# Routing tables ahead of the last dense units, half of the one-hots on ScalarE, and a ring of sixteen raw expert weights

## The chip, the cores and the metric

The kernel runs on one core of one Trainium2 chip. The metric is the device time in microseconds of one execution, the median of several runs. A core has TensorE (PE in the profile), VectorE (DVE), ScalarE (ACT), GpSimd (POOL), SyncE (SP, here only a queue that issues DMAs), and 16 DMA engines that all queues share. The engines run their own instruction streams and meet at semaphores.

## The reference

```python
x = x + long_conv(ctx, ctx, layernorm(x))       # state-space convolution, 16 heads
x = x + moe0(layernorm(x))                      # 16 experts, top 6, plus a shared one: computed dense
x = x + wkv(layernorm(x), ctx)                  # weighted running average over 128 time steps
x = x + moe1(layernorm(x))                      # below
def moe1(inp):                                  # 1024 tokens of 256
    h = w_norm * inp * rsqrt(mean(inp * inp) + eps)
    probs = softmax(h @ w_router)               # 32 experts
    w_topk, sel = top_k(probs, 4)
    pos = number of the token in its expert's queue
    buf[expert, pos] = h[token]                 # pos < 128, the rest is dropped
    y = (silu(buf @ w_gate) * (buf @ w_up)) @ w_down       # per expert, 256 -> 176 -> 256
    out = sum of y[expert, pos] * w_topk
    shared = sigmoid(h @ w_shared_gate) * ((silu(h @ sw_gate) * (h @ sw_up)) @ sw_down)
    return inp + out + shared
```

All in fp32. The kernel multiplies in a rounded fp32 type, so it splits an operand in a rounded high part and a rest, and adds three products.

## The kernel before

**Stages.** The first block computes the convolution. The second block holds all the rest. Its spine are 62 dense units of 128 hidden columns by half of the tokens (512): units 0 to 49 are the first mixture, 50 to 61 the shared expert of the last one (50 to 55 for the first half of the tokens, 56 to 61 for the second). A unit n is gate_up(n) (12 matmuls of 128x512, lines 1457 to 1482), silu_step(n) on ScalarE, hidden(n) on VectorE (times the up part), round_hidden(n) on ScalarE (high part), hidden_rest(n) on VectorE (rest), and down(n) (12 matmuls of 128x256, line 1498). round_chunk(n) rounds the unit's weights out of WRAW, a ring of four; load_low(n) on GpSimd's queue reads their rests from HBM.

**Between the units**, in an order that is written out by hand for each engine, stand the steps of the running average and of the routing. The running average works on two column tiles for each half of the tokens, called 0, 1 and 2, 3: steps_out, gap_parts, raised, factors (powers) and reciprocal on ScalarE; gaps, excess, weights_sum, denominator, numerator, correction and quotient on VectorE; differences and tokens_out on TensorE. Then add_pairs(1), the statistics, d_input(1) and d_normal(1) give the normalized rows of the second half; d_features(1) transposes them, router(1) computes the logits, logits_out and softmax_powers are ScalarE's part.

**Routing tables.** On VectorE largest(h), choose(h) and select(h) pick the four experts of half h (lines 1206 to 1241); queue_counts on TensorE counts per tile and expert; positions() gives each choice its place; one_hots(k) builds for choice k a one-hot of 128x1024 (line 1273) and its values; tables(k) on TensorE multiplies them, and tables_out() writes for each expert the list of rows (SRC), of destinations (DST) and of weights (WS) and raises tables_ok. All of it lies among units 56 to 61; tables_out() comes behind hidden_rest(61).

**Experts.** After tables_ok GpSimd issues ten gathers (each 128 rows of one expert from HBM, line 733; GR = 8 buffers, so from the ninth on a gather waits for a transpose), then in turn gather(j + 10) and scatter(j) (line 739). For expert j TensorE runs rows_t(j + 1), hidden_t(j - 2), expert_gate_up(j) and expert_down(j - 2) (lines 1586, 1608, 1599, 1621). ScalarE runs result_out, hidden_out, round_rows, expert_silu and round_weights(j + 2), VectorE the rests and expert_hidden. result_out(j) writes one of four Y buffers and waits until scatter(j - 4) has landed. Raw up and gate weights are in W1_1, four experts deep, loaded in pairs by SP (line 676) as soon as the rests of the pair two back are done; the down weights come four experts at a time (line 670). At the end the scattered rows are read back, one read per choice, and added to X.

## Time and profile before

| | us |
|---|---|
| median of 3 runs | 529.97 (525.37 to 530.13) |
| profiled execution, its own time | 528.53 |
| span of it, first to last instruction | 526.5 |
| TensorE busy | 428.1 (81%) |
| VectorE busy | 355.8 (68%) |
| ScalarE busy | 251.7 (48%) |
| GpSimd busy | 217.4 (41%) |
| DMA moved | 105.83 MB, mean 201 GB/s |

Times inside the kernel are counted from the first instruction. The share of busy time is a mean over stages with different limits; what a step is worth is read from the stage it stands in.

### The profile page before, as it was taken

To read this page: it belongs to the slowest core of one execution; us is meant where nothing else is said; L and a number is where in the kernel's file an instruction comes from. 1 tells how busy PE (TensorE), PEld (TensorE's weight loads), DVE (VectorE), ACT (ScalarE), POOL (GpSimd) and SP (SyncE) were. 2 spreads that over 40 slices of the span, in tenths; PEclk is the share of its full clock that TensorE was granted. 3 is DMA by queue.
4 is the path that set the end of the run, shared out by engine and by line. 5 is a ranking of instruction groups with operands and counts; after the bars stand their busy time and mean duration, and the time that the engine had idled before them with its cause. 6 is when DMAs were issued, how large, how long until landed. Compare 5 with 4: busy or idle time off the path is not lost.

```text
span 526.5 us, 7093 instructions
## 1 busy us (share of the span) xinstructions
PE 428.1 (81%) x2284; PEld 358.4 (68%) x2284; DVE 355.8 (68%) x616; ACT 251.7 (48%) x453; POOL 217.4 (41%) x211
## 2 busy tenths in 40 slices
PE   0799818999999999999999999546896898987800
PEld 0444418887888888887888888445795887776700
DVE  4799983647878755647887738895976566555344
ACT  1301025535545446588755629653422567776600
POOL 3399721023422340435354350003002777775443
PEclk9999955999999999999999999856999699999955
DMA  8870010299999997796998854218002579999392
GB/s 295 286 301 0 1 41 20 75 377 331 308 376 291 310 327 222 207 240 187 293 253 240 256 173 123 88 52 246 3 1 72 156 233 301 287 283 281 106 319 80
DMA packets 43884, 105.83 MB, mean 201 GB/s; under 512 B 6066, under 2 KB 13371, under 8 KB 43016
## 3 DMA queue, kind: packets, MB, share of 16 engines
q1 hardware_dynamic: 34584, 82.52, 49.0%
q0 software_dynamic: 8400, 22.67, 14.4%
q8 instruction: 18, 0.29, 0.2%
q10 hardware_dynamic: 864, 0.19, 0.2%
q14 instruction: 18, 0.15, 0.1%
HBM read 82.90 MB, written 22.74 MB: 201 GB/s over the span
## 4 chain that ended last, share of the span: by engine, by line
PE 47%; DVE 13%; DMA 10%; ACT 6%; issue 6%; SPq 2%; POOL 2%; DVEq 0%; ACTq 0%; POOLq 0%
PE PS L1479 23%; PE PS L1498 13%; DMA y_rows<-AREA,DST 7%; PE PS L1599 3%; PE PS L1621 2%; DVE HLO L1038 1%; DVE X L1442 1%; PE PS L1508 1%; ACT HHI L813 1%; DMA MIX<-cw_rows 1%; DVE HF L1031 1%; DMA ROWS<-y_rows 1%; POOL AREA L733 1%; PE PS L1559 1%; DVE ROWS L167 1%
## 5 line engine op out<-in xcount | busy, mean ns | idle before, releaser
L1038 DVE TENSOR_TENSOR HLO<-HF,HHI 128x512 fp32r<-128x512 f32 x62 | 66.7, 1078 | 66.2 <-ACT HHI L813 65.0
L722 POOL TENSOR_TENSOR MIX<-SGF,MIX 128x512 f32<-128x512 f32 x44 | 59.5, 1352 | 107.8 <-ACT SGF L807 79.1
L1479 PE MATMUL PS<-XHI,WHI 128*128 128x512 f32 x248 | 98.8, 399 | 1.2 <-DVE WLO L1053 1.2
L1479 PE MATMUL PS<-XLO,WHI 128*128 128x512 f32 x248 | 98.1, 396 | 0.0
L1479 PE MATMUL PS<-XHI,WLO 128*128 128x512 f32 x248 | 97.5, 393 | 0.0
L807 ACT ACTIVATE SGF<-PS 128x512 f32<-128x512 f32 x62 | 36.9, 597 | 106.6 <-PE PS L1479 106.5
L1498 PE MATMUL PS<-WHI,HHI 128*128 128x256 f32 x248 | 72.4, 292 | 3.6 <-DVE HLO L1038 3.5
L1498 PE MATMUL PS<-WLO,HHI 128*128 128x256 f32 x248 | 70.8, 285 | 0.0
L1498 PE MATMUL PS<-WHI,HLO 128*128 128x256 f32 x248 | 70.8, 285 | 0.0
L733 POOL DMA_INDIRECT AREA<-xn_rows,SRC x32 | 35.5, 1110 | 49.5 <-DVEq L1285 40.1
L1479 PEld LDWEIGHTS PS<-XHI,WHI 128*128 128x128 f32 x248 | 47.6, 192 | 9.9 <-DVE WLO L1053 1.4
L1479 PEld LDWEIGHTS PS<-XHI,WLO 128*128 128x128 f32 x248 | 47.2, 190 | 10.4
L1498 PEld LDWEIGHTS PS<-WHI,HHI 128*128 128x128 f32 x248 | 48.0, 194 | 8.6 <-DVE HLO L1038 6.6
L1479 PEld LDWEIGHTS PS<-XLO,WHI 128*128 128x128 f32 x248 | 47.5, 192 | 7.8
L792 ACT ACTIVATE WHI<-WRAW 128x768 fp32r<-128x768 f32 x62 | 51.7, 837 | 1.8 <-DMA WRAW<-in_wall 1.8
L1498 PEld LDWEIGHTS PS<-WLO,HHI 128*128 128x128 f32 x248 | 48.2, 194 | 1.6
L1498 PEld LDWEIGHTS PS<-WHI,HLO 128*128 128x128 f32 x248 | 48.0, 194 | 0.0
L813 ACT ACTIVATE HHI<-HF 128x512 fp32r<-128x512 f32 x62 | 38.7, 625 | 13.8 <-DVE HF L1031 13.6
L715 POOL DMA_DIRECT2D WLO<-low_parts x37 | 21.1, 570 | 57.0 <-PE PS L1498 55.9
L1621 PE MATMUL PS<-MIX,AT 88*128 88x256 f32 x128 | 33.8, 386 | 11.2 <-ACT AT L881 11.2
L739 POOL DMA_INDIRECT y_rows<-AREA,DST x32 | 33.8, 1055 | 19.6 <-ACT AREA L909 13.3
L1290 DVE TENSOR_TENSOR WLO<-W,WHI 128x704 fp32r<-128x704 f32 x32 | 28.6, 894 | 13.2 <-ACT WHI L893 13.1
(207 smaller groups left out, 799.0 us busy)
## 6 DMA issues: line engine op xcount, KB each, us to landing
WRAW<-in_wall SPq DMA_DIRECT2D x62, 384.0 KB, 4.8
WLO<-low_parts POOLq DMA_DIRECT2D x37, 384.0 KB, 4.9
W<-in_w SPq DMA_DIRECT2D x16, 704.0 KB, 5.8
low_parts<-WLO SPq DMA_DIRECT2D x25, 384.0 KB, 4.6
MIX<-in_w SPq DMA_DIRECT2D x8, 704.0 KB
y_rows<-ZR SPq DMA_DIRECT2D x16, 256.0 KB, 8.7
MIX<-cw_rows SPq DMA_DIRECT2D x16, 256.0 KB, 5.2
ROWS<-y_rows SPq DMA_DIRECT2D x3, 1024.0 KB, 5.8
```

The lines of the kernel that those rows point to most:

```text
L715: nc.gpsimd.dma_start(WLO[:, n % WLR, :], low_dram[source(n)]).then_inc(low_in[n % WLR], 16)
L722: nc.gpsimd.tensor_tensor(SGW[:, n % 2, :], SGF[:, n % 2, :], CWB[:, x % CWR, :], ALU.mult).then_inc(f_weighted, 1)
L733: nc.gpsimd.indirect_dma_start(XG[:, j % GR, :], None, xn_dram, bass.IndirectOffsetOnAxis(ap=SRC[:, j:j + 1], axis=0)).then_inc(gathered[j ...
L739: nc.gpsimd.indirect_dma_start(y_dram, bass.IndirectOffsetOnAxis(ap=DST[:, j:j + 1], axis=0), Y[:, j % RING, :], None, bounds_check=K1 * N ...
L792: nc.scalar.activation(WHI[:, n % WCH, :], WRAW[:, n % RAW, :], ACT.Copy).then_inc(w_rounded, 1)
L807: nc.scalar.activation(SGF[:, n % 2, :], PS[:, b_gate + n % 2, :], ACT.Silu).then_inc(f_silu, 1)
L813: nc.scalar.activation(HHI[:, n % 3, :], HF[:, n % 2, :], ACT.Copy).then_inc(f_hhi, 1)
L1038: nc.vector.tensor_tensor(HLO[:, n % 3, :], HF[:, n % 2, :], HHI[:, n % 3, :].bitcast(F32), ALU.subtract).then_inc(f_hlo, 1)
L1290: nc.vector.tensor_tensor(expert_part(WLO, e), W1_1[:, e % WR, :, :], expert_part(WHI, e).bitcast(F32), ALU.subtract).then_inc(w_lo, 1)
L1479: last = nc.tensor.matmul(PS[:, bank, :], low(w, n)[:, col:col + P], a[:, k, half(h), :].rearrange("p b t -> p (b t)"), start=(m == 0), st ...
L1498: last = nc.tensor.matmul(out_, a[:, n % 3, t * P:(t + 1) * P], low(w, n)[:, KT * 2 * P:], start=(c == 0 and t % 2 == 0 and m == 0), stop= ...
L1621: last = nc.tensor.matmul(PS[:, b_dn + j % 2, 0:C], AT[:, j % 2, k, :], W2_1[:, j % WR2, k, :], start=(k == 0), stop=(k == 1))
```

## The change

Four things are changed.

- The running average of the second half of the tokens (tiles 2 and 3) is reordered on ScalarE and VectorE: the powers and reciprocals stand ahead of round_chunk(54) and (55), and choose(0) and select(0) leave this place.
- The routing is rewritten and reordered: choose(0) stands behind d_normal(1), select(0) behind largest(1), select(1) ahead of hidden(56). positions() has five operations instead of ten, select two more of half size. one_hots is split in picks(k) and the one-hot itself; those of choices 0 and 2 are built on ScalarE as Relu(1 - (k - i)^2), eight Squares and one Relu. tables(0) to (3) stand ahead of down(58), and tables_out() ahead of hidden(59).
- Raw up and gate weights have a ring of eight pairs: two in W1_1, four in ROWS (free after the router), two in WRAW (free after the last chunks are rounded). Pairs 2 to 7 are loaded during the routing and the last units, the other eight in the expert part. Semaphores of the ring take over from those of TRAW.
- round_weights(0) and (1) and their rests stand some units earlier.

```diff
 WCH = 5
 WLR = 6
...
+
+        def up_landed(g):
+
+            return 16 * (g // RAWP + 1 + (g % RAWP >= RAWP - NSC))
...
+            OHD = AREA[:, 6 * UB:6 * UB + NB * P].rearrange("p (i t) -> p i t", i=NB)
...
+            def raw_pair(g):
+
+                q = g % RAWP
+                if q < WR // 2:
+                    return W1_1[:, 2 * q:2 * q + 2, :, :]
+                if q < RAWP - 2:
+                    o = (2 * q - WR) * KT * 2 * F
+                    return ROWS[:, o:o + 2 * KT * 2 * F].rearrange("p (r k f) -> p r k f", r=2, k=KT)
+                o = 2 * (RAWP - 1 - q)
+                return WRAW[:, o:o + 2, 0:KT * 2 * F].rearrange("p r (k f) -> p r k f", k=KT)
+
+            def raw_expert(e):
+
+                return raw_pair(e // 2)[:, e % 2, :, :]
...
@@ -670,12 +692,25 @@
                     sp.dma_start(W2_1[:, s4:s4 + 4, :, :],
                                  w2_1[:, 4 * q:4 * q + 4, :, :]).then_inc(ring_w2[s4 // 4], 16)
 
-                for g in range(WR // 2, E1 // 2):
-                    sp.wait_ge(w_lo, 2 * g - WR + 2)
-                    s2 = 2 * g % WR
-                    sp.dma_start(W1_1[:, s2:s2 + 2, :, :], w1_1[:, 2 * g:2 * g + 2, :, :]).then_inc(ring_w1[s2 // 2], 16)
-                    if g % 2 and g // 2 >= WR2 // 4:
-                        load_down(g // 2)
+                def load_up(g):
+                    sp.dma_start(raw_pair(g), w1_1[:, 2 * g:2 * g + 2, :, :]).then_inc(ring_w1[g % RAWP], 16)
+
+                sp.wait_ge(d_rows, 32)
+                sp.wait_ge(d_logit, 2)
+                for g in range(WR // 2, RAWP - 2):
+                    load_up(g)
+                sp.wait_ge(w_rounded, NU - 2)
+                load_up(RAWP - 2)
+                sp.wait_ge(w_rounded, NU)
+                load_up(RAWP - 1)
+                for g in range(RAWP, E1 // 2):
+                    sp.wait_ge(w_lo, 2 * (g - RAWP) + 2)
+                    load_up(g)
+                    if g % 2 == 0 and g > RAWP:
+                        load_down((g - RAWP) // 2 + 1)
+                for q in range(5, E1 // 4):
+                    load_down(q)
+                sp.wait_ge(w_lo, 2 * (E1 // 2 - 2))
...
+                def one_hot_act(k):
+
+                    act.wait_ge(d_ck, k // 2 + 1)
+                    for i in range(NB):
+                        nc.scalar.activation(OHD[:, i, :], IOTA1[:, :], ACT.Square, bias=CK[:, k, i:i + 1],
+                                             scale=-1.0).then_inc(d_square, 1)
+                    act.wait_ge(d_square, NB * (k // 2 + 1))
+                    nc.scalar.activation(flat(OHA[:, 0, :, :]), flat(OHD[:, :, :]), ACT.Relu, bias=ONES[:, 0:1],
+                                         scale=-1.0).then_inc(d_onehot_act, 1)
...
-                    act.wait_ge(ring_w1[g % (WR // 2)], 16 * (g // (WR // 2) + 1))
+                    act.wait_ge(ring_w1[g % RAWP], up_landed(g))
...
-                    nc.scalar.activation(expert_part(WHI, e), W1_1[:, e % WR, :, :], ACT.Copy).then_inc(w_hi, 1)
+                    nc.scalar.activation(expert_part(WHI, e), raw_expert(e), ACT.Copy).then_inc(w_hi, 1)
...
-                round_chunk(54)
                 silu_step(53)
-                round_hidden(52)
                 gap_parts(2)
                 gap_parts(3)
+                nc.scalar.preload_act_table_set("natural_log_exp_and_others")
+                powers(2)
+                round_hidden(52)
+                raised(2)
+                raised_power(2)
+                powers(3)
+                raised(3)
+                raised_power(3)
+                reciprocal(2)
+                round_chunk(54)
+                softmax_powers(0)
                 round_hidden(53)
+                reciprocal(3)
                 round_chunk(55)
-                nc.scalar.preload_act_table_set("natural_log_exp_and_others")
-                softmax_powers(0)
-                raised(2)
-                factors(2)
-                raised(3)
-                factors(3)
-                reciprocal(2)
-                reciprocal(3)
...
-                for n in range(56, NU):
-                    silu_step(n)
-                    if n > 56:
-                        round_hidden(n - 1)
-                    if n + 2 < NU:
-                        round_chunk(n + 2)
-                    if n == NU - 1:
-                        round_weights(0)
-                round_hidden(NU - 1)
+                silu_step(56)
+                round_chunk(58)
+                silu_step(57)
+                round_hidden(56)
+                round_chunk(59)
+                silu_step(58)
+                one_hot_act(0)
+                round_chunk(60)
+                round_hidden(57)
+                one_hot_act(2)
+                round_chunk(61)
+                round_hidden(58)
+                silu_step(59)
+                round_weights(0)
+                round_hidden(59)
+                silu_step(60)
                 round_weights(1)
+                round_hidden(60)
+                silu_step(61)
+                round_hidden(61)
...
+                    v_link(nc.vector.tensor_tensor_scan(flat(RK[:, t, :]), RES1[:, 0:4 * E1], flat(SEL[:, t, :]), 0.0,
+                                                        ALU.mult, ALU.add))
+                    v_do(nc.vector.tensor_tensor(RS[:, t, :], RK[:, t, :], SEL[:, t, :], ALU.mult))
+                    v_do(nc.vector.scalar_tensor_tensor(VN[:, t, :], RK[:, t, :], float(NTOK),
+                                                        per_tile(VAL[:, 0, t], 4, E1), ALU.mult, ALU.add))
+                    v_sync()
...
+                    v_link(nc.vector.scalar_tensor_tensor(all_(INC), all_(INC), 1.0, all_(TOT),
...
+                    v_link(nc.vector.scalar_tensor_tensor(all_(RK), all_(POS), float(P + 1), all_(RS),
                                                           ALU.is_lt, ALU.mult))
-                    v_do(nc.vector.scalar_tensor_tensor(all_(POS), all_(POS), 1.0, all_(SEL), ALU.add, ALU.mult))
-                    v_do(nc.vector.tensor_tensor(PR[:, :, :], PR[:, :, :], SEL[:, :, :], ALU.mult))
-                    v_link(nc.vector.tensor_scalar(VN[:, :, :], RK[:, :, :], -1.0, float(NTOK), ALU.add, ALU.mult))
-                    v_link(nc.vector.tensor_tensor(VN[:, :, :], VN[:, :, :], per_tile(VAL[:, 0, :], NB, E1), ALU.add))
-                    v_do(nc.vector.tensor_tensor(VN[:, :, :], VN[:, :, :], SEL[:, :, :], ALU.mult))
...
+                def picks(k):
...
-                    v_link(nc.vector.tensor_tensor(
+                    if k % 2 == 0:
+                        nc.vector.engine_nop().then_inc(d_ck, 1)
...
+                def one_hot_vec(k):
+                    nc.vector.tensor_tensor(
                         OHA[:, k % 2, :, :], IOTA1[:, :].rearrange("p (o c) -> p o c", o=1).broadcast_to([P, NB, P]),
-                        CK[:, k, :].rearrange("p (i o) -> p i o", o=1).broadcast_to([P, NB, P]), ALU.is_equal))
-                    nc.vector.engine_nop().then_inc(d_onehot, 1)
+                        CK[:, k, :].rearrange("p (i o) -> p i o", o=1).broadcast_to([P, NB, P]),
+                        ALU.is_equal).then_inc(d_onehot, 1)
...
+                    v_link(nc.vector.scalar_tensor_tensor(DF[:, :], tab[:, 0:NT1], -1.0 - NTOK, DZ[:, :], ALU.add, ALU.add))
...
-                largest(0)
-                hidden(52)
                 gaps(2)
                 gaps(3)
-                hidden_rest(52)
-                hidden(53)
+                hidden(52)
                 excess(2)
                 excess(3)
-                hidden_rest(53)
-                choose(0)
-                select(0)
+                largest(0)
+                hidden(53)
                 weights_sum(2)
                 denominator(2)
+                hidden_rest(52)
                 weights_sum(3)
                 denominator(3)
                 numerator(2)
                 numerator(3)
+                hidden_rest(53)
                 correction(2)
                 correction(3)
                 quotient(2)
...
+                choose(0)
+                d_features_rest(1)
                 add_shared(0)
-                d_features_rest(1)
                 largest(1)
+                select(0)
                 choose(1)
+                select(1)
                 hidden(56)
-                select(1)
+                positions()
+                picks(0)
+                hidden_rest(56)
+                picks(1)
+                one_hot_vec(1)
                 hidden(57)
-                hidden_rest(56)
-                positions()
+                picks(2)
                 hidden_rest(57)
-                one_hots(0)
+                picks(3)
+                one_hot_vec(3)
                 hidden(58)
                 hidden_rest(58)
-                one_hots(1)
+                tables_out()
                 hidden(59)
+                weights_rest(0)
                 hidden_rest(59)
-                one_hots(2)
                 hidden(60)
+                weights_rest(1)
                 hidden_rest(60)
-                one_hots(3)
                 hidden(61)
                 hidden_rest(61)
-                weights_rest(0)
-                tables_out()
-                weights_rest(1)
...
-                    pe.wait_ge(d_onehot, k + 1)
+                    if k % 2:
+                        pe.wait_ge(d_onehot, k // 2 + 1)
+                    else:
+                        pe.wait_ge(d_onehot_act, k // 2 + 1)
...
                 gate_up(56)
                 gate_up(57)
                 queue_counts()
+                gate_up(58)
                 down(56)
-                gate_up(58)
+                tables(0)
+                tables(1)
+                gate_up(59)
                 down(57)
-                gate_up(59)
-                tables(0)
+                tables(2)
+                tables(3)
                 down(58)
                 gate_up(60)
-                tables(1)
                 down(59)
                 gate_up(61)
-                tables(2)
                 down(60)
-                tables(3)
                 down(61)
                 pe.wait_ge(tables_ok, 1)
                 rows_t(0)
```

## Rows read from the trace of the kernel before

**Rows 1.** The page's part 2: DMA busy tenths, 40 slices of 13.16 us.

```profile
DMA  8870010299999997796998854218002579999392
```

**Rows 2.** Windows: stretch, length, busy us (instructions) by engine, PEclk, DMA share, GB/s.

```profile
365.70:403.20 37.50, 35.84 (x213) 31.01 (x213) 29.10 (x69) 14.35 (x23) 0.00 (x0) 0.96 0.08 26
...
409.10:418.00 8.90, 8.33 (x34) 7.56 (x35) 4.26 (x9) 4.35 (x11) 7.07 (x7) 0.59 0.35 100
419.40:450.40 31.00, 27.82 (x169) 25.14 (x167) 19.00 (x36) 23.18 (x59) 24.31 (x22) 1.00 0.87 276
450.40:480.30 29.90, 24.47 (x145) 21.88 (x145) 17.38 (x33) 21.04 (x54) 23.48 (x22) 1.00 0.92 283
```

**Rows 3.** The chain of waits, 365 to 404 us: start, us, what.

```profile
365.91 4.19 PE PS L1479 x12
...
381.29 2.75 PE PS L1479 x12
...
403.18 5.89 issue
```

**Rows 4.** The same chain in the expert part, 430 to 445 us.

```profile
438.41 0.22 PE PS L1586 x2
...
440.69 0.22 PE PS L1586 x2
```

**Rows 5.** Timeline of GpSimd: start, us, engine, line, operation, tiles.

```profile
403.43 1.51 POOL L733 DMA_INDIRECT AREA<-xn_rows,SRC  x1 [40.10 <-DVEq L1285]
...
419.37 1.02 POOL L739 DMA_INDIRECT y_rows<-AREA,DST  x1 [1.25 <-ACT AREA L909]
...
480.27 1.00 POOL L739 DMA_INDIRECT y_rows<-AREA,DST  x1 [0.30 <-issue]
...
500.81 0.98 POOL L739 DMA_INDIRECT y_rows<-AREA,DST  x1 [0.98 <-ACT AREA L909]
```

**Rows 6.** Who waited for whom, 403 to 503 us: total us, times, longest.

```profile
PE PS L1621 <- ACT AT L881: 11.2, 9, 2.5
...
ACT AREA L909 <- DMA y_rows<-AREA,DST: 10.1, 5, 2.4
...
ACT WHI L893 <- DMA W<-in_w: 3.1, 4, 1.8
```

**Rows 7.** DMA issues, 403 to 482 us: count, KB, median us to landing.

```profile
W<-in_w SPq DMA_DIRECT2D x14, 704.0 KB, 5.3
...
y_rows<-AREA,DST POOLq DMA_INDIRECT x23, 7.4
```

**Rows 8.** Timeline of VectorE, 331 to 383 us.

```profile
331.07 0.29 DVE L1216 TENSOR_REDUCE MX<-EX 128x4 f32<-128x128 f32 x1 [1.76 <-ACT SIG L869]
...
335.29 0.67 DVE L1131 TENSOR_TENSOR AREA<-AREA,ROWS 128x512 f32<-128x512 f32 x1
...
374.13 0.42 DVE L1246 COPY TOT<-PS 128x256 f32<-128x256 f32 x1
...
379.46 0.42 DVE L1262 SCALAR_TENSOR_TENSOR EX<-RK,GT 128x256 f32<-128x256 f32 x1
...
381.04 1.23 DVE L1273 TENSOR_TENSOR AREA<-IOTA,CK 128x1024 f32<-128x1024 f32 x1
```

**Rows 9.** Timeline of TensorE at tokens_out(1), idle time before it in brackets.

```profile
349.31 0.90 PE L1540 MATMUL PS<-IDENT,AREA 128*128 128x128 f32 x3 [13.61 <-DVE AREA L1158]
```

**Rows 10.** Timeline of ScalarE, 329 to 332 us.

```profile
329.33 1.28 ACT L977 ACT_TABLE_LOAD   x1
330.62 0.31 ACT L868 ACTIVATE EX<-SH 128x128 f32<-128x128 f32 x1
330.84 0.19 ACT L869 ACTIVATE SIG<-LG 128x4 f32<-128x4 f32 x1
330.94 0.71 ACT L837 ACTIVATE AREA<-AREA,LIFT 128x508 f32<-128x508 f32 x1
331.55 0.61 ACT L842 ACTIVATE AREA<-AREA 128x512 f32<-128x512 f32 x1
```

More of the change, by code:

```diff
@@ L43 @@
 WLR = 6
+RAWP = 8
 EARLY = 3
@@ L127, in build @@
         raw_in = [sem(f"raw_in{r}") for r in range(RAW)]
-        ring_w1 = [sem(f"ring_up{i}") for i in range(WR // 2)]
+        ring_w1 = [sem(f"ring_up{i}") for i in range(RAWP)]
         zero_rows = sem("zero_rows"); c_zero = sem("c_zero")
@@ L422, in build @@
         low_out = [sem(f"low_out{r}") for r in range(WLR)]; low_in = [sem(f"low_in{r}") for r in range(WLR)]
-        t_raw = [sem(f"t_raw{c}") for c in range(NSC)]; t_hi = sem("t_hi"); t_lo = sem("t_lo"); t_out = [sem(f"t_out{r}") for r in range(2)]
+        t_hi = sem("t_hi"); t_lo = sem("t_lo"); t_out = [sem(f"t_out{r}") for r in range(2)]
         f_gate = sem("f_gate"); f_up = sem("f_up"); f_silu = sem("f_silu"); f_weighted = sem("f_weighted")
@@ L448, in build @@
         v_summed = sem("v_summed"); p_summed = sem("p_summed")
+        d_ck = sem("d_ck"); d_square = sem("d_square"); d_onehot_act = sem("d_onehot_act")
         DT = 6
@@ L548, in build @@
             TOT = fb("TOT", [P, E1, NB]); INC = fb("INC", [P, E1, NB])
-            TMP, POS, VN = EX, GT, EQ
+            TMP, POS, VN, RS = EX, GT, EQ, CE
             CK = fb("CK", [P, K1, NB])
@@ L794, in separate_round @@
                 def separate_round(c):
-                    act.wait_ge(t_raw[c], 16)
+                    act.wait_ge(ring_w1[RAWP - NSC + c], 16)
                     if c:
@@ L838, in raised, with powers @@
                                          bias=LIFT[:, u % KT:u % KT + 1], scale=-1.0).then_inc(c_raised, 1)
-                def factors(u):
+                def powers(u):
                     act.wait_ge(c_relu, 2 * u + 2)
@@ L945, in _ @@
                     if n == 32:
+                        powers(0)
                         raised(0)
-                        factors(0)
+                        raised_power(0)
                     if n == 34:
+                        powers(1)
                         raised(1)
-                        factors(1)
+                        raised_power(1)
                     if n == 38:
```

13 lines of the change are left out of this document (4 added, 9 removed).

## The prediction

> **What bounds the kernel now.** I read the page's slices first. In slices of 13.2 us, the DMA row is 8 from 355 to 368 us, then 0, 0 and 2 until 408, and 9 in every slice from 434 to 487 [rows 1]. Then the windows: from 365.7 to 403.2 us TensorE is busy 35.84 of 37.5 us, so the last dense units are bound by TensorE; in the expert part it is busy about 27.8 of 31.0 and 24.5 of 29.9 us while the DMA share is 0.87 and 0.92 [rows 2]. The chain of waits has two things to see: 5.89 us in which TensorE stands still between the last dense unit and the first rows [rows 3], and the same step of two neighbouring experts 2.28 us apart where nothing waits (438.41 and 440.69) [rows 4]. Against that 2.28 stands GpSimd: its first scatter starts at 419.37, the one of expert 22 at 480.27, the last at 500.81 us [rows 5]. So experts 0 to 22 go by in 60.9 us, 2.77 each, and the last nine gaps take 20.5 us, 2.28 each. GpSimd issues a gather and a scatter for each expert while gathers are left; one is 1.02 us, the other about as long, each followed by 0.30 us, together 2.6. The remaining 0.17 is congestion: ScalarE waits 10.1 us in five places for a scatter to land before it may reuse one of four Y buffers, and TensorE 11.2 us behind it [rows 6]; a scatter takes 7.4 us to land in the median [rows 7]. Before the first scatter GpSimd must issue eleven gathers, 403.43 to about 418. That queue sets the start of the expert part.
>
> **The reordering of 320 to 349 us.** VectorE works through choose(0) and select(0) from 331.07 to 335.29, and only then begins weights_sum(2); TensorE stands idle 13.61 us until quotient(3) is done [rows 8, 9]. After the change ScalarE loads the exponential tables before round_hidden(52), at about 327.6 (1.28 us [rows 10]), and both powers of unit 2 (0.61 us each, overlapping) are ready at 330.0. weights_sum(2) so starts 5.3 us earlier. Of that 1.3 us are given back by hidden_rest(52) and (53), now in the middle of this chain, and 0.1 by a wait for the third power. Net 3.9 us: what begins at 349.2, behind quotient(3), can begin at 345.3. The new wait: round_chunk(54) is queued behind reciprocal(2), so gate_up(54) starts at about 336.2 in place of 327.2 and, after 9 us of idleness, at the low clock (12 matmuls cost 4.2 us while the clock rises, 2.75 at full clock [rows 3]). gate_up(54), down(52), gate_up(55), down(53) then end at about 347, tokens_out at 348, and add_pairs(1) wants it at 347.9. The cover is gone to within some tenths. Bounds of this part: 1.5 us gained, if the low clock lasts through both units, to 5.3; I take 3.9. gate_up(56) starts near 361.8.
>
> **Tables ahead of the last units.** choose(0) and select(0) don't vanish: they stand now between d_normal(1) and select(1). choose(0) is under the transposes and copies of d_features(1), but select(0) (with two more 128x128 operations, 2.9 us) lies in front of choose(1), whose powers are ready 1.7 us earlier. hidden(56) stands behind select(1). My times: d_sel 369.8, hidden(56) done 371.5. TensorE is free at 361.8 + 4.2 + 2.75 = 368.8: it idles 0.9 us ahead of queue_counts and 0.6 ahead of gate_up(58). positions is cut from ten operations (from 374.13 to the first pick at 379.46, less one hidden_rest of 0.6, is 4.7 us [rows 8]) to five, 2.8 us, and ends at 374.3. picks(0) takes 1.5 us (379.46 to 381.04), hidden_rest(56) follows: down(56) starts at 376.5, 2.2 us after gate_up(58) ends.
>
> One-hots on ScalarE aren't in the trace. Eight Squares of 128x128 with a pointer bias: the nearest row, Exp of 128x128, is 0.31 us and the next instruction starts 0.22 us after it; a pointer bias makes 128x508 take 0.71 where 128x512 without takes 0.61 [rows 10]. So between 8 x 0.22 = 1.8 and 8 x 0.41 = 3.3 us, taken at 0.31 spacing, 2.5 us. The Relu of 128x1024: between 0.71 and 2 x 0.71 = 1.4, by the slope of the rows (0.30 us for 384 more) 1.1. One_hot_act is 3.7 us against 1.23 on VectorE [rows 8]. tables(0) so starts at 379.8 and not 378.0: 1.8 us more of idle TensorE. The second, one_hot_act(2), runs from 383.1 to 386.9 under gate_up(59) and costs nothing; if that cover were gone, 3.7 us. The Trainium skill's page "ScalarE: Activation LUTs", section "Rules for kernel authors", says to keep relu and its like on VectorE, which speaks against this move; the rows agree on the price of one, but VectorE is spared 2.5 us in which the hidden parts can be served.
>
> TensorE's work is unchanged, 35.8 us [rows 2]; 361.8 + 35.8 + 5.5 of stalls (0.9, 0.6, 2.2, 1.8) = 403.1 us. The dense stage ends where it ended; the 3.9 us of the front are eaten by the stalls. What is gained is that tables_out stands ahead of hidden(59), at about 392. Gathers 0 to 7 are then issued (8 x 1.3 = 10.4 us) by 402.5, beside 11 us of idle DMA, and land in about 5 us. Gathers 8 to 10 wait for the transposes of rows 0 to 2.
>
> **Start of the experts.** The first transpose comes at 403.1 instead of 409.06, at full clock, where before the clock was 0.59 until 418 [rows 2]. I follow the first three experts: down(0) at 408.6, limited by the rests of expert 2's weights on ScalarE and VectorE, result_out(0) and its scatter at 411.0. Before: 419.37 [rows 5]. This term is 8.4 us. It isn't added to the 5.89 of the wait: it contains it.
>
> **The ring.** Of the 14 pairs of weights loaded in the expert part (704 KB each [rows 7]) eight are left; 4.3 MB move, two thirds of it into the empty DMA time at 362 to 372. Loads for pairs 8 to 15 are still issued as soon as a buffer is free, until expert 15, so the first 15 experts see the same DMA load as now: 15 x 2.77. From there only GpSimd's own 2.6 per expert: 7 x 2.6. The scatter of expert 22 comes at 411.0 + 41.6 + 18.2 = 470.8. The rest, 20.5 us before, is TensorE's pace of 2.28 for nine experts; TensorE is further ahead of GpSimd when landings are shorter, so it can be as little as 18: I take 19.0. The last scatter starts at 489.8 against 500.81, 11.0 us earlier. Behind it nothing changes. The new waits on SP's queue (d_rows and d_logit ahead of the four early pairs, w_rounded 60 and 62 ahead of the next two, w_lo 28 ahead of the loads back into ROWS) have only loads of weights or the results behind them; the last is met near expert 28, before the results are wanted. The early pairs are issued at about 362, when the last low parts (GpSimd's queue, behind plain(1)) are on their way: even 5 us later those would be in time for gate_up(59) at 383. The gathers pass nothing on GpSimd's queue, which is empty from 363 on. This term is 11.0 - 8.4 = 2.6 us. Its bounds: 0 (2.77 for all, 20.5 behind) and 6.2 us (2.6 throughout, 18 behind: 411.0 + 57.2 + 18 = 486.2).
>
> The sum: 8.4 + 2.6 = 11.0. The profiled execution took 528.5 us (span 526.5 and 2.0 around it), so 517.5; the median of the runs is 1.4 above it, and I place the new median at 518.
>
> **Rivals.**
> 1. The ring frees more: the half with fewer loads is under 2.6, and scatters land at once. Speaks for it: all five waits for a landing lie in the busy part. Against: GpSimd's two instructions per expert don't shrink. 528.5 - 8.4 - 6.2 gives 513.9, and 512.5 with the upper bound of the reordering.
> 2. The ring gives nothing and the front loses: GpSimd and the last loads pace as before, and one of the new stalls is 3 us longer: two table loads around each set of Squares (1.28 us each [rows 10], 5.1 in all, half of it ahead of tables(0) or gate_up(59)), or the low clock through gate_up(54) and (55). Speaks for: the Squares stand between Silus, and no Square is in the trace. Against: Relu runs between two Silus without a load. 8.4 - 3 = 5.4 gives 523. The Trainium skill's "ScalarE: Activation LUTs", section "What ACT_TABLE_LOAD costs", counts 2.66 us for a switch with its drain; the row shows 1.28, and by the page's figure four switches would be 10.6 where the rows make 5.1.
> 3. No change within 1%: both happen, or the tables come so late (one_hot_act(2) no longer under gate_up(59)) that gathers start near 398: 526 to 530.
> 4. Slower: the clock. The dense stage gets gaps of 0.6, 0.9, 2.2 and 1.8 us; if TensorE were granted 1.2 GHz from the 2.2 us gap at 374 on, the work left in the stage (35.8 less two and a half units, 24 us) takes 48, and 528.5 - 11 + 24 gives 541.5. It decides once the low clock has cost 11 us. Against it: 2.5 us of idleness in the expert part left the clock at 1.00 (window 450.4 to 480.3 [rows 2]). The Trainium skill's page "TensorE: Matmul & The Clock Gate", section "HAM oscillation — how this bites in real kernels", tells of a kernel thrown back to the low clock by the wait of each iteration; by that rule this rival holds, by the row it doesn't.
> 5. The change doesn't do what it says: the pairs loaded early aren't needed early, since ScalarE waits only 3.1 us for weights now [rows 6]. Then only the order counts, 528.5 - 8.4 = 520.1. It lies inside the forecast's upper edge.
>
> **How the numbers follow.** Forecast (515 to 520.5): 0.50. Rival 1 (510 to 515): 0.17. Rival 2 (520.5 to 524.7): 0.20. Rival 3: 0.09. Rival 4: 0.04. Faster by over 1% (about what a measurement of this kernel can tell from no change) means under 524.7: 0.50 + 0.17 + 0.20 = 0.87; within 1% 0.09; slower 0.04. The range 510 to 523.5 leaves out rivals 3 and 4 and the edge of 2, under 0.2.
>
> **What would show it.** Right: TensorE's idle piece before tokens_out split in two, with gate_up(54) near 336; first gather near 392; first transpose within 1.5 us of 403; clock 1.00 from there; first scatter near 411 and that of expert 22 near 471; DMA digits above 5 at 362 to 375 and under 7 after 450; mean landing under 6 us in the second half. Wrong: a table load at the Squares; tables_out after 396; a GpSimd pace of 2.77 to the end; the granted clock under 0.9 between 375 and 403. Wrong altogether would be the forecast if the last scatter didn't follow GpSimd's queue but a load of weights.

## The result, and the profile after

| us | before | after |
|---|---|---|
| median (range) of 4 runs | 528.03 (525.37 to 530.13) | 520.73 (517.05 to 523.96) |
| ratio after/before, 95% interval | | 0.9858 [0.9822, 0.9893] |
| profiled execution, its span | 528.53, 526.5 | 523.96, 522.2 |

The kernel is 1.4% faster, 7.3 us where 11.0 were forecast (518.0; the range 510 to 523.5 holds the time). The profiled execution is the longest of the four after; the two profiled ones are 4.6 us apart, and the traces are compared on that. Some executions of a kernel are disturbed and over 1.5% longer than its fastest; medians, ranges and ratios leave them out, and of the profiles of e3 and e4, which are of such executions, only the parts ahead of the first scatter are read.

The page of the kernel after, part 2 (40 slices of 13.05 us): granted clock and DMA in tenths.

```profile
PEclk9999965999999999999999999786899999998855
DMA  8880011199999997686979855139614488754282
```

Against [rows 1] the DMA row has 9 and 6 from 352 to 379 us (it was 8 and 0), where the early ring loads go, and 5, 4, 2 from 457 to 496 us, where it was 9, 9, 3. The clock row shows 7, 8, 6 and 8 from 326 to 379 us. The same in windows (columns as in [rows 2]):

```profile
362.40:404.00 41.60, 38.15 (x216) 33.01 (x216) 28.76 (x73) 21.80 (x41) 8.11 (x8) 0.90 0.48 170
...
413.20:443.20 30.00, 26.44 (x161) 24.01 (x160) 18.54 (x35) 22.53 (x57) 23.72 (x21) 1.00 0.84 267
443.20:474.60 31.40, 28.03 (x163) 25.51 (x161) 18.67 (x34) 22.60 (x59) 24.57 (x23) 0.95 0.64 180
474.60:497.20 22.60, 17.16 (x88) 14.54 (x86) 7.87 (x16) 11.66 (x31) 9.96 (x10) 0.91 0.40 123
```

The DMA share of the second half of the expert part fell from 0.92 [rows 2] to 0.64. GpSimd's busy time there, 24.57 of 31.4 us, is the share it had before (23.48 of 29.9). Here is its timeline, which decides:

```profile
393.10 1.06 POOL L768 DMA_INDIRECT AREA<-xn_rows,SRC  x1 [32.40 <-DVEq L1349]
...
413.17 1.02 POOL L774 DMA_INDIRECT y_rows<-AREA,DST  x1 [4.37 <-ACT AREA L956]
...
474.57 1.14 POOL L774 DMA_INDIRECT y_rows<-AREA,DST  x1 [0.31 <-ACT AREA L956]
...
482.07 0.98 POOL L774 DMA_INDIRECT y_rows<-AREA,DST  x1 [3.75 <-ACT AREA L956]
...
496.17 0.98 POOL L774 DMA_INDIRECT y_rows<-AREA,DST  x1 [0.98 <-ACT AREA L956]
```

| us | before [rows 5] | after | forecast |
|---|---|---|---|
| first gather | 403.43 | 393.10 | 392 |
| first scatter | 419.37 | 413.17 | 411.0 |
| scatter of expert 22 | 480.27 | 474.57 | 470.8 |
| last scatter | 500.81 | 496.17 | 489.8 |
| experts 0 to 22 | 60.9 | 61.4 | 59.8 |
| the last nine gaps | 20.5 | 21.6 | 19.0 |

So 6.2 us were gained before the first scatter; the expert part gave back 0.5, the tail 1.1. The last two are within what profiles of like kernels differ by: in this one and in e6, e9, e11 and e13 below, whose ring and Y buffers are the same, experts 0 to 22 take 60.3 to 63.4 us and the last nine gaps 19.4 to 21.9 (mean 20.6).

The chain of waits after, from the reordered front to the first experts:

```profile
336.94 5.49 PE PS L1545 x12
...
376.24 2.46 ACT AREA L912 x8
378.72 1.16 ACT AREA L915
379.92 4.08 PE PS L1644 x32
...
404.08 1.66 DVE X L1263 x4
405.74 0.34 DVE XGL L1359
406.12 1.26 PE PS L1668 x6
```

gate_up(54) begins at 336.94 (forecast 336.2); the eight Squares and the Relu take 3.6 us (3.7) and no table load stands between them; tables(0) begins at 379.92 (379.8). Then four operations of add_shared(1), line 1263, stand between the last down product and the rests of the first rows. They weren't in the forecast.

The waits after, 404 to 500 us (columns as in [rows 6]):

```profile
POOL y_rows L774 <- ACT AREA L956: 16.9, 10, 4.4
...
ACT AREA L956 <- DMA y_rows<-AREA,DST: 11.1, 5, 2.8
...
PE PS L1690 <- ACT AT L928: 10.1, 7, 2.3
```

ScalarE still waits 11.1 us in five places for a scatter to land (10.1 before [rows 6]), though the DMA engines are far emptier. Two of TensorE's waits behind it, in its timeline:

```profile
468.75 1.55 PE L1690 MATMUL PS<-MIX,AT 88*128 88x256 f32 x4 [2.12 <-ACT AT L928]
481.62 1.13 PE L1690 MATMUL PS<-MIX,AT 88*128 88x256 f32 x4 [1.90 <-ACT AT L928]
```

### The profile page after: what moved, and what is told of

Read it like the earlier page. It is cut to its first block, busy times and chain, and to the rows that moved or that the text cites. A ratio compares the mean times of both kernels' runs of the same rounds, so it can differ in the third digit from the quotient of the medians.

```text
span 522.2 us, 7109 instructions
## 1 busy us (share of the span) xinstructions
PE 430.1 (82%) x2284; PEld 359.6 (69%) x2284; DVE 354.6 (68%) x613; ACT 259.5 (50%) x471; POOL 217.1 (42%) x211
## 4 chain that ended last, share of the span: by engine, by line
PE 50%; DVE 10%; DMA 9%; ACT 8%; issue 4%; POOL 2%; SPq 1%; DVEq 0%; ACTq 0%; POOLq 0%
PE PS L1545 24%; PE PS L1564 13%; DMA y_rows<-AREA,DST 6%; PE PS L1690 3%; PE PS L1668 3%; PE PS L1644 1%; DVE X L1508 1%; PE PS L1574 1%; POOL AREA L768 1%; DMA WRAW<-in_wall 1%; DMA ROWS<-y_rows 1%; PE PS L1625 1%; DMA MIX<-cw_rows 1%; DVE HLO L1099 1%; ACT HHI L848 1%
## 5 line engine op out<-in xcount | busy, mean ns | idle before, releaser
L1545 PE MATMUL PS<-XHI,WHI 128*128 128x512 f32 x248 | 100.8, 406 | 10.1 <-ACT WHI L827 8.9
L1545 PE MATMUL PS<-XLO,WHI 128*128 128x512 f32 x248 | 99.6, 402 | 0.0
L1545 PE MATMUL PS<-XHI,WLO 128*128 128x512 f32 x248 | 98.9, 399 | 0.0
L774 POOL DMA_INDIRECT y_rows<-AREA,DST x32 | 34.3, 1072 | 23.7 <-ACT AREA L956 16.9
L1690 PE MATMUL PS<-MIX,AT 88*128 88x256 f32 x128 | 34.8, 395 | 10.1 <-ACT AT L928 10.1
L311 POOL TENSOR_TENSOR KV<-ROWS 128x1024 f32<-128x1024 f32 x16 | 30.8, 1942 | 16.6 <-PE PS L412 9.1
```

The source lines that it names most:

```text
L311: nc.gpsimd.tensor_tensor(KV[:, h % KVR, :, :, :], c.rearrange("p n (i o) -> p n i o", o=1).broadcast_to([P, KT * NB, HD, HD]), c.rearrang ...
L774: nc.gpsimd.indirect_dma_start(y_dram, bass.IndirectOffsetOnAxis(ap=DST[:, j:j + 1], axis=0), Y[:, j % RING, :], None, bounds_check=K1 * N ...
L1545: last = nc.tensor.matmul(PS[:, bank, :], low(w, n)[:, col:col + P], a[:, k, half(h), :].rearrange("p b t -> p (b t)"), start=(m == 0), st ...
L1690: last = nc.tensor.matmul(PS[:, b_dn + j % 2, 0:C], AT[:, j % 2, k, :], W2_1[:, j % WR2, k, :], start=(k == 0), stop=(k == 1))
```

## The experiments

Each ratio below is to the kernel before, timed on the same chip, with its 95% interval; medians are in us. Unless it says otherwise, each kernel is the kernel after with the edit shown. S0, S22 and S31 are the starts of the scatters of experts 0, 22 and 31.

### What paces the experts: no weight loads, and the ring undone

**e1_no_expert_loads** takes the loads of pairs 8 to 15 and of the later down weights out of the expert part. All instructions of the engines stay, but the later experts compute on stale weights.

```diff
-                for g in range(RAWP, E1 // 2):
-                    sp.wait_ge(w_lo, 2 * (g - RAWP) + 2)
-                    load_up(g)
-                    ...
```

> The changed kernel without any load of weights in the expert part (up and gate weights of pairs 8 to 15, down weights from expert 8 on are left out; the experts compute on stale weights, all instructions stay). Congestion theory, the one of the prediction: GpSimd's pace falls from 2.79 us per expert (413.17 to 474.57 us for the first 22 steps) to 2.6, so that the scatter of expert 22 comes 57 us after the first, and no instruction on GpSimd takes more than about 1.1 us. Rival: the long GpSimd instructions (1.5 to 1.7 us, every fourth to sixth) are GpSimd's own and stay; 60 to 62 us for the same 22 steps although the DMA engines are mostly idle, and the time is within 3 us of the changed kernel's.

Measured: 517.42 (two runs), ratio 0.9774 [0.9706, 0.9842]. Its windows:

```profile
413.00:445.00 32.00, 30.30 (x184) 27.41 (x182) 21.27 (x39) 24.48 (x62) 25.29 (x23) 1.00 0.28 85
445.00:475.00 30.00, 26.51 (x140) 23.86 (x141) 16.28 (x30) 20.84 (x53) 23.60 (x22) 0.89 0.29 91
```

The DMA share is 0.28, and yet S0 to S22 takes 62.5 us, 2.84 per expert. Traffic doesn't pace them. The tail is another matter: S22 to S31 takes 16.9 us, less than in any other profile with four Y buffers (19.4 us or more). The profiled execution is 6.4 us shorter than that of the kernel after: 4.7 of them are the tail, and about 2 were already there at differences(1), ahead of everything that was changed. GpSimd's timeline shows what sets the pace up to S22:

```profile
412.17 1.53 POOL L761 DMA_INDIRECT AREA<-xn_rows,SRC  x1 [0.30 <-PE PS L1648]
414.01 1.02 POOL L767 DMA_INDIRECT y_rows<-AREA,DST  x1 [0.30 <-issue]
415.33 0.98 POOL L761 DMA_INDIRECT AREA<-xn_rows,SRC  x1 [0.30 <-issue]
416.62 1.69 POOL L767 DMA_INDIRECT y_rows<-AREA,DST  x1 [0.30 <-issue]
...
421.21 1.60 POOL L761 DMA_INDIRECT AREA<-xn_rows,SRC  x1 [0.30 <-PE PS L1648]
...
425.72 1.69 POOL L767 DMA_INDIRECT y_rows<-AREA,DST  x1 [0.30 <-issue]
```

It never waits longer than the fixed 0.30, but about every fourth instruction takes 1.2 to 1.7 us. In the kernel after, ten instructions between S0 and S22 are over 1.2 us. The sum closes: 22 scatters of 1.02 + 0.30 and 21 gathers of 0.97 + 0.30 are 55.7 us, and what the ten are longer than that adds 5.4, together 61.1 of the 61.4. The kernel before has ten such instructions in this stretch too, worth 4.8 us.

What makes them long can be read beside VectorE's timeline. weights_rest (line 1354 in the kernel after) subtracts two operands in SBUF for 0.89 us:

```profile
418.85 0.89 DVE L1354 TENSOR_TENSOR WLO<-ROWS,WHI 128x704 fp32r<-128x704 f32 x1 [0.34 <-ACT WHI L940]
418.94 1.69 POOL L774 DMA_INDIRECT y_rows<-AREA,DST  x1 [0.30 <-issue]
420.93 0.97 POOL L768 DMA_INDIRECT AREA<-xn_rows,SRC  x1 [0.30 <-issue]
421.13 0.89 DVE L1354 TENSOR_TENSOR WLO<-ROWS,WHI 128x704 fp32r<-128x704 f32 x1 [0.34 <-ACT WHI L940]
```

The scatter at 418.94 begins 0.09 us after a weights_rest and ends 0.89 us after its end. The gather at 420.93 begins 0.20 us before the next one and is short. This holds throughout: in the 14 profiles 149 gathers and scatters from S0 to S31 are over 1.2 us, and every one begins while a weights_rest is running and ends 0.84 to 0.90 us after its end. rows_rest, which reads one operand from PSUM, doesn't do it (109 began with over 0.2 us of one to go, none took more than 1.02). So the excess is time in which GpSimd's instruction is held until VectorE's is done. How many are hit depends on how the two engines' steps fall together: 7 to 13 up to S22. No run moved weights_rest, so what its place is worth is not measured.

**e2_ring_of_four** takes the ring of sixteen back and keeps the new order.

```diff
-                for g in range(WR // 2, RAWP - 2):
+                for g in range(WR // 2, E1 // 2):
+                    sp.wait_ge(w_lo, 2 * g - WR + 2)
                     load_up(g)
```

> The changed kernel with only its ring undone: raw up and gate weights in four buffers again and all 14 pairs loaded in the expert part. If the ring gives what I forecast for it (2.6 us), the time is 2.6 us above the changed kernel's, by a slower pace from expert 15 on. If the ring gives nothing, the times agree within 1 us and the whole gain (7 us) is the order. If the early loads are worth more than the order, it is 5 us or more above.

Measured: 523.52 (518.52 to 525.81), ratio 0.9857 [0.9785, 0.993], beside 0.9858 with the ring. S0 to S22: 62.0 us, S22 to S31: 20.9. Its DMA share is 0.93 from 445 to 475 us, and a scatter takes 7.4 us to land in the median against 4.9 with the ring (403 to 482 us); neither shows in the time. The ring gives nothing that can be measured by itself; the two ratios are known to about 0.7%, 3.8 us, so the times alone don't exclude the forecast 2.6 us, but the profiles show no sign of it: S0 to S31 takes 82.9 us here, 83.0 after and 79.7 to 84.1 in e6, e9, e11 and e13.

### The tail: more Y buffers

**e5_y8** has eight Y buffers in place of four.

```diff
-RING = 4
+RING = 8
```

> The changed kernel with eight Y buffers in place of four. Landing theory: ScalarE's waits for a landed scatter (11.1 us in five places) and TensorE's behind them vanish; GpSimd's queue stays the bound while gathers are left (22 steps in 61 us), and the nine last scatters, whose experts are then already computed, follow at 1.3 us each: 12 to 14 us in place of 21.6, time 7 to 9 us under the changed kernel's. Rival: what holds the tail is TensorE's own 2.28 us per expert and the clock; less than 3 us.

Measured: 516.58 (514.34 to 517.26), ratio 0.976 [0.9704, 0.9816]: 4.1 us under the kernel after, where 7 to 9 were expected. Its list of waits has none of ScalarE for a landed scatter, though a scatter takes 7.0 us to land in the median (403 to 482 us) against 4.9 after. S0 to S22 takes 63.1 us (twelve long instructions), but the last nine gaps take 13.4 instead of 21.6. Its last scatters:

```profile
483.31 0.98 POOL L775 DMA_INDIRECT y_rows<-AREA,DST  x1 [0.30 <-issue]
484.59 0.98 POOL L775 DMA_INDIRECT y_rows<-AREA,DST  x1 [0.30 <-issue]
...
489.30 0.98 POOL L775 DMA_INDIRECT y_rows<-AREA,DST  x1 [0.98 <-ACT AREA L957]
```

They follow each other at 1.29 us: TensorE had results waiting, since it had been free to run ahead of GpSimd. With four buffers it can't: ScalarE's wait for a landed scatter is then mostly a wait for GpSimd to have issued it. e1 agrees, where landings take 2.4 us in the median and ScalarE still waits 8.0 us in five places. In the tail TensorE's pace and clock count (granted clock 0.92 from 474.6 to 496.2 us after, 1.00 in e1 from S22 to S31).

**e8_before_y8** is the same edit on the kernel before.

> The kernel before with eight Y buffers in place of four, all else as it was. Landing theory: the tail from expert 22 to 31 shrinks from 20.5 to 12 to 14 us, 6 to 8 us under the kernel before: as much as the whole change. If the loads of weights, which run to the end in this kernel, hold the experts back, the gain is 3 us or less.

Measured: 526.87 (523.01 to 529.06, 9 runs), ratio 0.9968 [0.9932, 1.0003], where 6 to 8 us were expected: no gain that can be told from none. S22 to S31 is 16.8 instead of 20.5, but S0 to S22 is 62.1 instead of 60.9. Its waits, 405 to 502 us, have a line that the kernel after with eight buffers has not:

```profile
ACT WHI L894 <- DMA W<-in_w: 8.4, 4, 2.9
```

That was 3.1 us before [rows 6]. With Y buffers to spare, ScalarE waits for the weights of the ring of four. This is the nearest the runs come to a use for the ring of sixteen: eight Y buffers gain 3.7 us of tail without it and 8.2 with it. The ring alone beside eight buffers and the new order wasn't run, so that share of it is argued and not shown.

### The front

**e3_front_undone** puts the old order of the running average of tiles 2 and 3 back, and leaves the early tables.

```diff
+                round_chunk(54)
                 ...
-                powers(2)
-                round_hidden(52)
+                softmax_powers(0)
                 ...
-                round_chunk(54)
-                softmax_powers(0)
```

> The changed kernel with the order of the running average of the second half as it was before (choose(0) and select(0) back in front of weights_sum(2), round_chunk(54) and (55) ahead of the powers). The prediction's reading: the front loses its 3 us (gate_up(56) near 365.7 instead of 362.7), but select(0) no longer stands ahead of select(1), which gives back up to 3 us of stalls in the dense stage; the last dense unit ends within 1 us of where it ends in the changed kernel, time within 1 us. Rival: the 3 us of the front are a net gain, since choose(0) and select(0) are hidden in their new place; the last dense unit ends 3 us later and the time is 3 us longer.

Measured: 524.8 (522.03 to 526.63, 8 runs), ratio 0.9911 [0.9877, 0.9945]. Its profile mixes two things, for after the new gaps TensorE was granted a low clock (windows, the second holds tables(0)):

```profile
365.40:380.00 14.60, 12.12 (x43) 9.44 (x42) 10.66 (x34) 7.98 (x14) 0.00 (x0) 0.80 0.83 309
380.00:396.00 16.00, 14.89 (x65) 13.42 (x66) 9.37 (x18) 9.46 (x21) 0.00 (x0) 0.57 0.14 44
```

So the comparison was made again with TensorE kept at work in those gaps.

**e9_fill** adds 20 matmuls of 128x256 whose results nobody reads ahead of tables(0) and down(56).

```diff
+                keep_busy(12)
                 ...
+                keep_busy(8)
```

> The changed kernel with 20 matmuls of 128x256 added on TensorE whose result is never read (12 ahead of down(56), 8 ahead of tables(0)), sized to the two new gaps of 2.0 and 1.2 us: 12 x 0.12 = 1.4 and 8 x 0.12 = 1.0 us. Clock theory: the new gaps of the dense stage make TensorE's granted clock fall in many executions (it was 0.5 to 0.65 for 2 to 12 us behind them in four of five profiles), which costs 1 to 6 us; with the gaps filled the clock stays at 1.00 from 372 to 404 us, the last dense unit ends 41 us or less behind the start of gate_up(56), and the median is 2 to 4 us under the changed kernel's 520.7 with fewer slow executions. Rival: the falls come of something else (the time since the last full load, or chance), they stay, and the time is the same or 1 us longer.

Measured: 522.05 (520.31 to 523.28, 5 runs), ratio 0.9875 [0.9827, 0.9924]. Its profile has a granted clock of 1.00 from 366 to 409 us, and the spread of its five runs is narrower, but the gain of 2 to 4 us that was expected of it didn't come.

**e13_front_undone_fill** is e3 with this fill.

> The kernel with the old order of the running average (as e3) and the 20 added matmuls in the two gaps of the dense stage (as e9). Clock theory for e3: its profile had the clock at 0.50 to 0.67 from 380 to 396 us, which cost 5 us; with the gaps filled the clock stays at 1.00 there and the last dense unit ends 41 to 42 us behind the start of gate_up(56) instead of 47. What is then left of the front's effect is 3 us: last dense unit at 406 to 407 us, time 2.5 to 3.5 us above e9's 522.1. Rival, the prediction's reading (the 3 us of the front are eaten by select(0) in its new place): the same time as e9 within 1 us.

Measured: 524.26 (522.92 to 528.62), ratio 0.9925 [0.9878, 0.9971]. From differences(1) on TensorE to gate_up(56) it takes 44.9 us against 40.6 in e9, and to the first scatter 94.5 against 91.1. Its median is 2.2 us above that of e9 (2.5 to 3.5 expected; the intervals of the ratios overlap). TensorE's idle piece ahead of tokens_out(1) is whole again:

```profile
351.98 1.97 PE L1606 MATMUL PS<-IDENT,AREA 128*128 128x128 f32 x8 [14.29 <-DVE AREA L1219]
```

The reordering is worth 4.3 us at gate_up(56) (forecast 3.9), and 3.4 of them reach the first scatter. What was expected of the prediction's reading, that without select(0) in its new place the dense stage gives all of it back, missed: the stage from gate_up(56) on is 0.9 us shorter (40.5 against 41.3). From differences(1) to S0 it was 98.2 us before and 91.3 after, 6.9 less; by subtraction the early tables are the other half, which no run tested alone.

### One-hots on ScalarE

**e4_onehots_vector** builds all four one-hots on VectorE; **e11_fill_vec** does the same on top of e9.

```diff
-                one_hot_act(0)
-                one_hot_act(2)
+                one_hot_vec(0)
+                one_hot_vec(2)
```

> The changed kernel with all four one-hots on VectorE. By my reading the first one-hot takes 1.24 us on VectorE against 3.6 on ScalarE, so tables(0) starts 1.5 to 2.4 us earlier than at 379.9 us and tables_out comes 1 to 2 us before 393; time 0 to 2 us shorter than the changed kernel's. Rival: VectorE becomes the bound between picks(1) and hidden(58), and tables_out comes 1 to 2.5 us later; the time is 0 to 2.5 us longer.

Measured: 522.3 (518.66 to 524.37, 6 runs), ratio 0.9869 [0.9828, 0.9909]. tables(0) begins 17.3 us after gate_up(56), 17.5 in the kernel after; the 1.5 to 2.4 us that were expected aren't there. What follows is confounded by the clock (0.50 from 380 to 388 us).

> All four one-hots on VectorE and the 20 added matmuls (as e9), so that the clock disturbs the comparison less. If the move to ScalarE pays, tables_out comes later than in e9, whose first gather starts 30.4 us behind gate_up(56), by 1 to 2.5 us, and the time is 0 to 1 us longer, as GpSimd has slack ahead of its ninth gather. If it costs, the first gather comes 1 to 2 us earlier; the time stays the same within 1 us in either case.

Measured: 519.45, ratio 0.9856 [0.9808, 0.9904], e9 having 0.9875 (the intervals overlap). First gather 30.85 us after gate_up(56) against 30.36 in e9, first scatter 50.9 against 50.4. The move to ScalarE is worth 0.5 us where it stands, and nothing that the time shows.

### The missed step, and the best combination

**e6_shared_late** puts add_shared(1) behind the rests of the second rows.

```diff
-                add_shared(1)
                 ...
+                    if j == 0:
+                        add_shared(1)
```

> The changed kernel with add_shared(1) on VectorE moved behind rows_rest(1). In the changed kernel it stands between the last dense unit and the first expert's rest (404.08 to 405.74 us) and TensorE waits 1.65 us for it. Theory: the first scatter comes 1.5 us earlier after the last dense unit (9.1 us now) and the time falls by about as much. Rival: the first three experts are bound by the rests of the weights; less than 0.5 us.

Measured: 523.08, ratio 0.9885 [0.9819, 0.9952]. From the end of the last dense unit to S0 it takes 8.26 us against 9.13: the place was right, with 0.9 us of the 1.5 expected, which the time doesn't show. **e7_y8_shared_late** has both edits.

> The changed kernel with eight Y buffers and add_shared(1) behind rows_rest(1). e5 alone took 516.6 us, e6 alone moved the first scatter from 9.1 to 8.3 us behind the last dense unit without a gain in time. If GpSimd's queue is the bound, those 0.8 us carry to the end: 515.5 to 516. Else 516.6 as e5.

Measured: 518.75 (515.14 to 522.84), ratio 0.9855 [0.9784, 0.9926], no better than e5 (516.58) where 515.5 to 516 was expected; the intervals overlap, and the tail is as short (13.0 us).

**e12_y8_late_gather12** has both edits of e7, and besides ten gather buffers and twelve gathers issued ahead.

```diff
-GR = 8
-GAHEAD = 10
-RING = 4
+GR = 10
+GAHEAD = 12
+RING = 8
```

> e7 with ten gather buffers instead of eight and twelve gathers ahead instead of ten, so that two more are issued in the 8 us in which GpSimd is idle before the first scatter. If GpSimd's queue of 2.79 us per expert is the bound, the stretch in which each expert costs a gather and a scatter is two experts shorter: 2.6 us less than e7, 513 to 513.5. Rival: the queue isn't the bound once eight Y buffers are there, and TensorE's 2.28 us per expert is reached earlier: 1 us or less.

Measured: 512.82 (511.65 to 514.5), ratio 0.9709 [0.9666, 0.9753], the best of all: 2.9% under the kernel before, 1.5% under the one after. A window, and its first and last scatters:

```profile
413.00:445.00 32.00, 32.00 (x198) 29.82 (x197) 23.25 (x43) 27.52 (x72) 25.60 (x22) 1.00 0.90 269
```

```profile
412.60 1.02 POOL L779 DMA_INDIRECT y_rows<-AREA,DST  x1 [2.69 <-ACT AREA L961]
...
473.99 0.98 POOL L779 DMA_INDIRECT y_rows<-AREA,DST  x1 [0.30 <-issue]
...
485.62 0.99 POOL L779 DMA_INDIRECT y_rows<-AREA,DST  x1 [0.30 <-issue]
```

Thirteen gathers are out before the first scatter, TensorE never stands still from 413 to 445 us, and from S0 to S31 (73.0 us, before 81.4) GpSimd waits for nobody. The expert part is now its queue alone: 31 scatters of 1.32 and 19 gathers of 1.27 us are 65.1, and thirteen long instructions add 8.0, together 73.1. Against e7 this stretch is 1.4 us shorter (73.0 for 74.4) and not the 2.6 expected, since thirteen instructions are held by weights_rest against nine. The median hit the expected 513, 5.9 under that of e7, by more than this term: the two profiled executions (514.50 and 515.14) are 0.6 apart.

## Why the prediction was right or wrong

**The front and the dense stage: right, to about a microsecond.** gate_up(54) came at 336.94 after 8.91 us of idleness at the low clock (its 12 matmuls took 5.49 us, not 4.2), tokens_out at 348.18 (348), gate_up(56) at 362.45 (361.8), the gaps ahead of gate_up(58) and down(56) were 0.6 and 2.0 (0.6, 2.2), the last dense unit ended at 404.04 (403.1), the first transpose began at 403.88 (403.1). Part of this agreement is two misses that cancel: the gaps of 0.9 ahead of queue_counts and 1.8 ahead of tables(0) weren't there (0 and 0.1), and gate_up(56), gate_up(57) and down(56) took about 2 us more at the low clock than in the sum, which carried 35.8 us over from the kernel before; 0.7 us ahead of down(61) weren't forecast. That the early tables move the gathers and not the end of the dense stage is what the trace shows. e13 against e9 gives the reordering 4.3 us against 3.9. The Trainium skill's advice ("ScalarE: Activation LUTs", "Rules for kernel authors") to keep relu on VectorE is borne out by e11 only so far that the move won nothing in the time; where it stands, ScalarE's place was 0.5 us better.

**Start of the experts: 6.2 us, not 8.4.** I took down(0) to be "limited by the rests of expert 2's weights". Of the 2.2 us that are missing, 0.9 are the later end of the dense stage; the other 1.2 lie behind it (9.1 us for 7.9). What failed there is that I didn't walk VectorE's queue from the last hidden_rest on: add_shared(1) waits there for the last down product and stood ahead of rows_rest(0). Before, it lay in the 5.89 us in which TensorE waited for the gather. With that wait gone its 1.66 us are bare: TensorE idles 1.65 us at 406.12 and 0.72 at 409.71. e6 moved it and got 0.9 back.

**The ring: nothing that can be measured, not 2.6 us.** The step that failed is "The remaining 0.17 is congestion". I set GpSimd's pair at 2.6 us from short instructions and gave what was left to the DMA traffic. e1 took that traffic away and kept the pace (2.84), e2 took the ring away and kept the time. The 0.17 is in GpSimd's queue: every fourth instruction or so is 0.3 to 0.7 us longer, held until VectorE's weights_rest is done. The trace before had it: ten such instructions, 4.8 us in 22 experts. The lower bound of that term (2.77 for all) was the true value, within what profiles differ by. DMA digits and landing times fell as forecast (4.9 us in the median against 7.4 [rows 7]), which shows how an effect can be right and worth nothing. The mechanism of rival 5, only the order counts, is what happened. That its 520.1 is 0.6 under the median is luck, for the front it took as 8.4 gave 6.2. And that the time lies in the range I owe to the range's width and not to the sum: by the profiled pair 4.6 of 11.0 us came.

**The tail: 21.6, not 19.0 us.** I expected TensorE to be further ahead of GpSimd "when landings are shorter". It is not, since four Y buffers tie it: a scatter that was issued at 473.25 took 7.5 us to land (DMA share 0.63 from 473.2 to 480.8 us), result_out waited for it, and TensorE stood still 1.90 us. e5 shows the tie: 13.4 us with eight buffers, although landings were longer. Landings count too, but less: with no loads of weights at all (e1) the tail took 16.9, one profile and at a granted clock of 1.00, while the ring, which only moves loads, brought nothing (mean 20.6 of five profiles against 20.5 before). So the 21.6 of the one profile overstates the miss: the term of 1.5 us was about 0. I had read the wait for landings as a sign of congestion; it is first a count of buffers.

**The slow clock: rival 4, given 0.04, happened in part.** I set 1.00 against it on the strength of one window of [rows 2]. After the new gaps the granted clock was 0.64 from 376 to 380 us in the kernel after and 0.57 from 380 to 388 in e2; from gate_up(56) to the end of the last dense unit it takes 41.6 and 44.4 us, against 41.3 in e9 and e6 at 1.00. That is up to 3 us with this order, not the 24 of the rival, since the clock came back. The Trainium skill ("TensorE: Matmul & The Clock Gate", "HAM oscillation — how this bites in real kernels") tells of a kernel that falls back at each wait, and its waits are longer than any gap here (2.0 us and less), so the prediction's "by that rule this rival holds" took more from the page than it states; the rows have such falls after these shorter gaps in some executions and not in others of the same order. In the four runs after, the mean granted clock rises from 0.923 to 0.933 as the time falls from 524.0 to 517.1. e9 removed the low clock there in its profile and narrowed the spread (520.3 to 523.3), but not the median; where its gain went stays open.

**Rivals 2 and 3** named a table load around the Squares and tables after 396 us. The trace has neither; the time of 520.73 falls just inside rival 2's interval (520.5 to 524.7) for another reason.

The sum against the two profiled executions: 6.2 (for 8.4) - 0.5 (for +1.1 at the experts) - 1.1 (for +1.5 in the tail) = 4.6 us. The 7.3 us between the medians hold 2.7 more, for which there is no trace. (The prediction's own steps, 517.5 and 1.4 above it, make 518.9 and not 518.)

## What to carry to other kernels

Before a remainder of a few per cent is called congestion, add up the bottleneck queue's own instructions, the long ones too; here that sum left 0.3 of 61.4 us. Then see what the other engines run when a long one begins. A wait for a transfer to land is first a matter of how many buffers there are: moving the loads elsewhere didn't shorten it, leaving them all out did in part, and four more buffers removed it. When a long wait is removed, walk every engine's queue behind it for work that had been hidden there.

## What the hardware showed that I had not expected

- Gathers and scatters on GpSimd, mostly 0.97 to 1.02 us, take up to 1.7 us when they begin while VectorE runs a weights_rest (0.89 us, both sources in SBUF): they end 0.84 to 0.90 us after it. One that begins before it isn't longer, nor is one that begins during a rows_rest (a source in PSUM). The DMA share (0.28 or 0.9) makes no difference.
- A scatter of 128 rows took 2.4 to 9.4 us to land after its issue (403 to 482 us, kernel after), one of 7.5 us at a DMA share of 0.63.
- After gaps of about 2 us the granted clock fell to near half in some profiles and stayed at 1.00 in others of the same order of work (0.64 from 376 to 380 us after, 1.00 in e6).
- Square with a pointer bias and Relu run between Silus without a table load; eight 128x128 Squares take 2.46 us, one beginning every 0.3 us.
